# Node update: relu and residual of four of ten columns go from VectorE to GpSimd

## The chip, the cores and the metric

The kernel runs on one core of a Trainium2 chip. The metric is device time in microseconds (us), the median of several runs. Engines are named as in the profile: PE is TensorE's matmul and PEld its weight load, DVE is VectorE, ACT is ScalarE, POOL is GpSimd, SP is SyncE (here it only issues transfers). L1808 is line 1808 of the kernel.

## What is computed

Two layers of a graph network over 50,000 nodes of 128 features and 50,000 edges. Each layer normalises the node rows, passes messages along the edges, sums them by node, and adds the result to the node row. The change touches only the end of the second layer, which is cut here to what matters:

```python
out_emb = jnp.where((deg > 0)[:, None], 0.5 * x + 0.5 * agg, x)   # x: normalised rows
y = jax.nn.relu(out_emb @ Wl + bl)
return x_before + y                                               # x_before: rows ahead of the norm
```

## The kernel before

The program runs in stages, one after the other: opening, nodes_in, attention, messages, nodes_out. The last stage, `nodes_out`, is the node update. It goes over the nodes in chunks of 1280: 128 partitions by NC = 10 columns, where a column holds the 128 features of one node in each partition. There are 39 full chunks and a short one of 80 nodes at the end. Ten buffers of each kind (NB_OUT) let ten chunks be under way.

Each engine has its own instruction stream, in the order of the code, and waits on semaphores.

- SP loads a chunk's message sums into `no_total` (L1773) and its node rows into `no_x` (L1775; for the first ten chunks the stage before has done that), and stores `no_x` to the output (L1778) once DVE has counted `res_done`. It issues the loads of chunk c+8, then waits for chunk c, then issues the store of chunk c.
- ACT writes the normalised rows to `no_mixed` (L1853), one column at a time, and copies the transposed tiles from PSUM (L1846, up to three columns at a time).
- DVE does `scales` (L1818, L1821: small factors), `mix` (L1791: one scalar_tensor_tensor for each column, `no_mixed` = `no_total` x factor + `no_mixed`), `finish` (L1800: matmul result in PSUM plus bias, into `no_total`, three columns at a time, in four groups of 3, 3, 3 and 1) and `settle` (L1808: one scalar_tensor_tensor over the whole chunk, `no_x` = max(`no_total`, 0) + `no_x`).
- PE transposes `no_mixed` (L1889) and multiplies it with Wl (L1880).
- POOL has nothing to do in this stage. In the stages before it issues indirect transfers.

DVE's order in one turn of its loop is: `settle` of chunk c; then for g = 0 to 3: `mix` group g of chunk c+2, `scales` of chunk c+4 (at g = 0), `finish` group g of chunk c+1. The counters that tie the engines together are `mixed_done`, `turn_done`, `turn_kept`, `mul_done`, `y_done` (one count for each `finish`) and `res_done`.

Of the kernel before, what the change touches and what calls it, by code (L numbers as in the profile page):

```python
# [21 lines left out]
ALU = mybir.AluOpType  # L22
# [6 lines left out]
D = 128  # L29
# [19 lines left out]
NC = 10  # L49
NB = 5  # L50
NB_OUT = 10
NCHUNKS = N // (P * NC)
TAIL = N - NCHUNKS * P * NC
NGROUP = 3
NGROUPS = -(-NC // NGROUP)
# [20 lines left out]
def wait_apart(eng, past, sem, value):  # L76


    wait_past(eng, sem, value)
    if not isinstance(value, int):  # L80
        eng.sem_inc(past, 1)
# [23 lines left out]
def uses(buf, buffers):  # L105

    return len(range(buf, NCHUNKS + 1, buffers))
# [1641 lines left out]
def nodes_out(nc, m, k, ahead, pairs, sums, out):  # L1749


    x1, x_in = ahead.x1, ahead.x_in
# [5 lines left out]
    ps_y = [m.ps(f"no_ps_y{i}") for i in range(2)]  # L1758
    sum_in = m.sems("no_sum_landed", NB_OUT)
    stored = m.sems("no_stored", NB_OUT)  # L1760
    biased, norm_done = m.sem("no_biased"), m.sem("no_norm_done")
    step, mixed_done, turn_done, turn_kept, mul_done, y_done, res_done = (
        m.sem("no_step"), m.sem("no_mixed_done"), m.sem("no_turn_done"), m.sem("no_turn_kept"),
        m.sem("no_mul_done"), m.sem("no_y_done"), m.sem("no_res_done"))
    with nc.Block(no_gpsimd_drain=True) as block:
        @block.sync
        def _(sp):
            def body(now, *ahead):
                coming = ahead[-1]
                if coming:  # L1770
                    p, n = coming.parts, coming.tiles
                    wait_apart(sp, k.sp_past, stored[coming.buf], 16 * coming.turn)
                    sp.dma_start(total[coming.buf][0:p, 0:n, :], coming.rows(sums, slice(0, AGG))).then_inc(sum_in[coming.buf], 16)  # L1773
                    if not (isinstance(coming.c, int) and coming.c < NB_OUT):
                        sp.dma_start(x1[coming.buf][0:p, 0:n, :], coming.rows(pairs, slice(0, HW))).then_inc(x_in[coming.buf], 16)  # L1775
                if now:
                    wait_apart(sp, k.sp_past, res_done, now.c + 1)
                    sp.dma_start(now.rows(out, slice(0, D)), x1[now.buf][0:now.parts, 0:now.tiles, 0:D]).then_inc(stored[now.buf], 16)  # L1778

            node_chunks(sp, body, lead=NB_OUT - 2, buffers=NB_OUT)  # L1780
            for h in range(NB_OUT):
                wait_apart(sp, k.sp_past, stored[h], 16 * uses(h, NB_OUT))

        @block.vector
        def _(v):
            def mix(ch, g):

                p, s = ch.parts, small[ch.buf]
                q, b, j0, n = ch.group(g)
                for j in range(j0, j0 + n):  # L1790
                    ins = v.scalar_tensor_tensor(out=mixed[ch.buf][0:p, j, :], in0=total[ch.buf][0:p, j, 0:D],  # L1791
                                                 scalar=s[0:p, 3, j:j + 1], in1=mixed[ch.buf][0:p, j, :], op0=ALU.mult,
                                                 op1=ALU.add)
                ins.then_inc(mixed_done, 1)

            def finish(ch, g):

                q, b, j, n = ch.group(g)
                v.wait_ge(mul_done, q + 1)  # L1799
                v.tensor_tensor(total[ch.buf][0:ch.parts, j:j + n, 0:D],  # L1800
                                ps_y[b][0:ch.parts, 0:n * D].rearrange("p (j f) -> p j f", j=n),
                                k.bl[0:ch.parts, :].unsqueeze(1).to_broadcast([ch.parts, n, D]), op=ALU.add).then_inc(y_done, 1)

            def settle(ch):

                x = x1[ch.buf][0:ch.parts, 0:ch.tiles, 0:D]
                v.wait_ge(y_done, ch.c * NGROUPS + ch.groups())
                v.scalar_tensor_tensor(out=x, in0=total[ch.buf][0:ch.parts, 0:ch.tiles, 0:D], scalar=0.0, in1=x,  # L1808
                                       op0=ALU.max, op1=ALU.add).then_inc(res_done, 1)

            def scales(ch, part):

                p, n, s, a, x = ch.parts, ch.tiles, small[ch.buf], total[ch.buf], x1[ch.buf]
                if part == 0:
                    v.wait_ge(sum_in[ch.buf], 16 * (ch.turn + 1))  # L1815
                    v.wait_ge(x_in[ch.buf], 16 * (ch.turn + Ahead.PIECES))  # L1816
                    wait_past(v, norm_done, ch.c - (NB_OUT - 1))
                    v.scalar_tensor_tensor(out=s[0:p, 4:6, 0:n], in0=a[0:p, 0:n, D + 1].unsqueeze(1).to_broadcast([p, 2, n]),  # L1818
                                           scalar=0.5, in1=x[0:p, 0:n, D:HW].rearrange("p j two -> p two j"),
                                           op0=ALU.max, op1=ALU.mult).then_inc(biased, 1)  # L1820
                    v.reciprocal(s[0:p, 3, 0:n], a[0:p, 0:n, D]).then_inc(step, 1)  # L1821

            def body(prev, now, next_, soon, coming):

                if prev:
                    settle(prev)
                if next_:
                    v.wait_ge(norm_done, next_.c + 1)
                    v.wait_ge(step, next_.c + 1)  # L1829
                for g in range(NGROUPS):  # L1830
                    if next_ and g < next_.groups():
                        mix(next_, g)
                    if coming:
                        scales(coming, g)
                    if now and g < now.groups():
                        finish(now, g)
            node_chunks(v, body, lead=4, buffers=NB_OUT)

        @block.scalar
        def _(act):  # L1840
            def turn(ch, g):
                p = ch.parts
                q, b, j, n = ch.group(g)
                act.wait_ge(turn_done, q + 1)
                wait_past(act, mul_done, q - 1)
                act.activation(turned[b][:, 0:n, 0:p], ps_t[b][:, 0:n * P].rearrange("p (j f) -> p j f", j=n)[:, :, 0:p],  # L1846
                               ACT.Copy).then_inc(turn_kept, 1)

            def norm(ch, g):
                p, s = ch.parts, small[ch.buf]  # L1850
                q, b, j0, n = ch.group(g)
                for j in range(j0, j0 + n):
                    ins = act.activation(mixed[ch.buf][0:p, j, :], x1[ch.buf][0:p, j, 0:D], ACT.Relu,  # L1853
                                         bias=s[0:p, 5, j:j + 1], scale=s[0:p, 4, j:j + 1])
                if g == ch.groups() - 1:
                    ins.then_inc(norm_done, 1)

            def body(now, _1, soon):
                if soon:
                    act.wait_ge(biased, soon.c + 1)  # L1860

                    wait_past(act, turn_done, (soon.c - (NB_OUT - 1)) * NGROUPS)
                for g in range(NGROUPS):
                    if now and g < now.groups():
                        turn(now, g)
                    if soon and g < soon.groups():
                        norm(soon, g)

            node_chunks(act, body, lead=2, buffers=NB_OUT)

        @block.tensor
        def _(pe):
            def multiply(ch, g):
                p = ch.parts
                q, b, j, n = ch.group(g)
                pe.wait_ge(turn_kept, q + 1)
                wait_past(pe, y_done, q - 1)
                for i in range(n):
                    y = ps_y[b][0:p, i * D:(i + 1) * D]
                    ins = pe.matmul(y, turned[b][:, i, 0:p], k.wl[:, :], start=True, stop=True)  # L1880
                ins.then_inc(mul_done, 1)

            def turn_over(ch, g):
                p = ch.parts
                q, b, j, n = ch.group(g)
                pe.wait_ge(mixed_done, q + 1)
                wait_past(pe, turn_kept, q - 1)
                for i in range(n):
                    ins = pe.transpose(ps_t[b][:, i * P:i * P + p], mixed[ch.buf][0:p, j + i, :], k.ident[0:p, 0:p])  # L1889
                ins.then_inc(turn_done, 1)  # L1890

            def body(now, next_):

                if not now:
                    turn_over(next_, 0)
                    return
                for g in range(now.groups()):
                    if g + 1 < now.groups():
                        turn_over(now, g + 1)
                    elif next_:  # L1900
                        turn_over(next_, 0)
                    multiply(now, g)

            node_chunks(pe, body, lead=1, buffers=NB_OUT)
# [63 lines left out]
```

## Time and profile before

| what | value |
|---|---|
| runs | 3119.20, 3124.67, 3116.59 us; median 3119.2 us |
| profiled execution | 3122.65 us, span 3120.9 us |
| DVE busy over the span | 1942.1 us (62%) |
| POOL busy over the span | 2166.0 us (69%), none of it in the last stage |
| last stage | from 2871 us to the end of the span |

The span is the time between the first and the last instruction of the trace. A row of a timeline gives the start in us, the duration in us, the engine, the line, the operation, what it writes and reads, the shape, how many instructions are merged in the row, and in brackets the idle time ahead of it and what ended it. "busy (x)" is busy time with the number of instructions.

### The profile page before, as it was taken

The numbers are of one execution on the slowest core, as the hardware profiler recorded it, in microseconds if no ns is written. First come the engines' busy times: TensorE is split into PE (matmuls) and PEld (weight loads), VectorE is DVE, ScalarE is ACT, GpSimd is POOL, SyncE is SP. The second block draws the span as 40 slices with busy tenths as digits, with TensorE's granted clock in tenths as the row PEclk, the third lists the DMA queues.
The fourth block names the chain that finished last, engine by engine and source line by source line (L and its number), as shares of the span: only waits on it lengthen the run. The fifth ranks groups of instructions, "written<-read, shape, count | busy, mean of one in ns | idle before, by whom it ended". The sixth has DMA issues, their size and how long they took to land. (4 is left out here: it accounts for less than half of the span.)

```text
span 3120.9 us, 35990 instructions
## 1 busy us (share of the span) xinstructions
PE 1297.3 (42%) x8254; PEld 1190.2 (38%) x8254; DVE 1942.1 (62%) x5782; ACT 1195.2 (38%) x2708; POOL 2166.0 (69%) x1973
## 2 busy tenths in 40 slices
PE   5777777412122221222234343344334433430766
PEld 5777777412111211122234333233333323320655
DVE  7666667687777767676757454445444443530999
ACT  5766666434333433333322211121122112111887
POOL 6776667677777777777778888888888888874000
PEclk9888878556555655556566666666566656665999
DMA  7888887534434443444333333333334444424996
GB/s 231 312 287 283 287 279 276 179 132 163 137 131 134 166 132 130 131 142 147 107 95 60 62 61 62 63 61 61 62 61 73 80 81 79 81 35 92 294 335 211
DMA packets 332502, 452.00 MB, mean 145 GB/s; under 512 B 43206, under 2 KB 272128, under 8 KB 327390
## 3 DMA queue, kind: packets, MB, share of 16 engines
q1 hardware_dynamic: 216542, 312.63, 29.2%
q0 software_dynamic: 113088, 137.57, 21.9%
q10 hardware_dynamic: 2752, 0.60, 0.1%
q14 instruction: 93, 0.76, 0.1%
q8 instruction: 27, 0.44, 0.1%
HBM read 209.19 MB, written 261.01 MB: 151 GB/s over the span
## 5 line engine op out<-in xcount | busy, mean ns | idle before, releaser
L1518 POOL DMA_INDIRECT sums<-me_out,me_to x392 | 634.2, 1618 | 150.4 <-issue 110.3
L705 POOL DMA_INDIRECT dst_rows<-in_x_dram,in_dst_at x392 | 373.2, 952 | 171.2 <-issue 113.9
L1510 POOL DMA_INDIRECT me_prod<-node_pairs,me_at x392 | 389.8, 995 | 121.5 <-issue 118.5
L1114 POOL DMA_INDIRECT node_pairs<-at_out,put_at x392 | 388.1, 990 | 119.4 <-issue 119.1
L282 POOL DMA_INDIRECT at_src<-by_src,src_at x392 | 374.7, 956 | 134.8 <-issue 118.5
L1400 PE MATMUL at_ps_t<-ident,at_h 128*128 128x128 f32 x392 | 102.0, 404 | 758.8 <-ACT at_h L1373 666.4
L1400 PEld LDWEIGHTS at_ps_t<-ident,at_h 128*128 128x128 f32 x392 | 72.1, 212 | 775.1 <-ACT at_h L1373 774.7
L1726 PE MATMUL me_ps_q<-w_dst,me_turned 128*128 128x128 f32 x784 | 141.7, 345 | 362.6 <-DVE me_prod L1641 362.6
L1582 DVE SCALAR_TENSOR_TENSOR me_same<-me_ps_r,me_keys,upto 128x128 f32<-128x128 f32 x392 | 115.3, 348 | 270.3 <-PE me_ps_r L1702 270.3
L1726 PEld LDWEIGHTS me_ps_q<-w_dst,me_turned 128*128 128x128 f32 x784 | 130.6, 254 | 372.4 <-issue 367.2
L1737 PE MATMUL me_ps_v<-me_msg,me_same 128*128 128x130 f32 x784 | 172.2, 351 | 202.4 <-DVE me_msg L1654 202.4
L1737 PEld LDWEIGHTS me_ps_v<-me_msg,me_same 128*128 128x128 f32 x784 | 149.1, 261 | 210.5 <-issue 180.1
L1635 DVE TENSOR_TENSOR me_to<-me_to_f,me_spill 128x14 int32<-128x14 f32 x28 | 4.9, 174 | 328.1 <-DMA sums<-me_out,me_to 328.0
L1853 ACT ACTIVATE no_mixed<-no_x,no_small 128x128 f32<-128x128 f32 x391 | 165.7, 486 | 70.0 <-DVE no_small L1818 70.0
L1677 ACT ACTIVATE me_turned<-me_ps_t 128x512 f32<-128x512 f32 x112 | 60.9, 544 | 316.9 <-PE me_ps_t L1715 316.7
L985 PE MATMUL ps_a<-proj,turned 128*128 128x132 f32 (+1 forms) x782 | 178.5, 315 | 7.6 <-DVE pair_rows L853 5.3
L986 PE MATMUL ps_b<-w_src,turned 128*128 128x128 f32 (+1 forms) x782 | 172.0, 307 | 0.0
L1281 DVE TENSOR_TENSOR at_out<-at_ps_p,b 128x512 f32<-128x512 f32 x112 | 67.4, 623 | 165.3 <-PE at_ps_p L1410 165.3
L1683 ACT ACTIVATE me_held<-me_logit,b 128x14 f32<-128x14 f32 x28 | 7.7, 276 | 421.4 <-DVE me_logit L1648 421.4
L922 ACT ACTIVATE src_rows<-pair_rows,small 128x128 f32<-128x128 f32 x391 | 166.4, 488 | 0.5 <-DVE small L840 0.5
L1373 ACT ACTIVATE at_h<-at_out,at_small 128x128 f32<-128x128 f32 x392 | 153.8, 479 | 26.7 <-DVE at_small L1259 26.7
L1689 ACT ACTIVATE me_out<-me_ps_v 128x390 f32<-128x390 f32 (+1 forms) x140 | 66.5, 475 | 241.2 <-PE me_ps_v L1739 194.8
(258 smaller groups left out, 4567.5 us busy)
## 6 DMA issues: line engine op xcount, KB each, us to landing
node_pairs<-pair_rows SPq DMA_DIRECT2D x39, 1300.0 KB, 7.6
at_dst<-by_dst SPq DMA_DIRECT2D x28, 924.0 KB, 8.5
by_src<-src_rows SPq DMA_DIRECT2D x39, 660.0 KB, 4.7
by_dst<-dst_rows SPq DMA_DIRECT2D x39, 660.0 KB, 8.7
sums<-blank SPq DMA_DIRECT2D x28, 910.0 KB, 6.4
no_total<-sums SPq DMA_DIRECT2D x39, 650.0 KB, 7.1
h_rev<-at_h SPq DMA_DIRECT2D x28, 896.0 KB, 3.8
me_h<-h_rev SPq DMA_DIRECT2D x196, 128.0 KB, 2.1
```

Source lines behind the costliest of these rows:

```text
L282: pool.indirect_dma_start(self.rows[b][:, j, :], None, by_src[:, :], bass.IndirectOffsetOnAxis(self.at[b][:, j:j + 1], 0)).then_inc(self.p ...
L705: pool.indirect_dma_start(dst_rows[coming.buf][:, j, 0:D], None, x[:, :], bass.IndirectOffsetOnAxis(dst_at[coming.buf][:, j:j + 1], 0)).th ...
L922: ins = act.activation(src_rows[node.buf][0:p, j, 0:D], pair_rows[node.buf][0:p, j, 0:D], ACT.Relu, bias=s[0:p, 7, j:j + 1], scale=s[0:p, ...
L985: pe.matmul(ps_a[b][0:p, i * XT:(i + 1) * XT], turned[b][:, i, 0:p], k.proj[:, 0:XT], start=True, stop=True)
L986: ins = pe.matmul(ps_b[b][0:p, i * D:(i + 1) * D], turned[b][:, i, 0:p], k.w1_src[:, :], start=True, stop=True)
L1114: pool.indirect_dma_start(pairs[:, :], bass.IndirectOffsetOnAxis(put_at[b][:, j:j + 1], 0), out_rows[b][:, j, :], None, bounds_check=N - 1 ...
L1400: ins = pe.transpose(ps_t[:, i * P:(i + 1) * P], h_rows[b][:, EC - 1 - (j + i), :], k.ident[:, :])
L1510: pool.indirect_dma_start(prod[b][:, j, :], None, halves[:, :], bass.IndirectOffsetOnAxis(at_in[b][:, j:j + 1], 0)).then_inc(picked[b], 16)
L1518: pool.indirect_dma_start(sums[:, :], bass.IndirectOffsetOnAxis(at_out[b][:, i:i + 1], 0), out[b][:, i, :], None, compute_op=ALU.add).then ...
L1726: ins = pe.matmul(ps_q[g % 2][:, i * D:(i + 1) * D], turned[g % 2][:, i, :], k.w1_dst[:, :], start=True, stop=True)
L1737: ins = pe.matmul(into, same[b][:, j + i, :], msg[:, j + i, :], start=True, stop=not two)
L1853: ins = act.activation(mixed[ch.buf][0:p, j, :], x1[ch.buf][0:p, j, 0:D], ACT.Relu, bias=s[0:p, 5, j:j + 1], scale=s[0:p, 4, j:j + 1])
```

## The change

GpSimd gets a program in this stage. For every full chunk it waits until all four `finish` groups of the chunk are done, takes the maximum with zero of the last four columns of `no_total` in place (a tensor_scalar, 128 x 512 elements), waits for its own result, and adds those columns to `no_x` (a tensor_tensor, 128 x 512). VectorE's `settle` covers the first six columns (SETTLED = 2 x NGROUP = 6) and waits for the first two `finish` groups only. SP's store of a full chunk waits for both engines. The short chunk at the end is left to VectorE.

```diff
+    rest_cut, rest_done = m.sem("no_rest_cut"), m.sem("no_rest_done")
+    SETTLED = 2 * NGROUP
...
                 if now:
                     wait_apart(sp, k.sp_past, res_done, now.c + 1)
+                    if now.tiles == NC:
+                        wait_apart(sp, k.sp_past, rest_done, now.c + 1)
                     sp.dma_start(now.rows(out, slice(0, D)), ...)
...
+        @block.gpsimd
+        def _(pool):
+            def body(now):
+                if now.tiles < NC:
+                    return
+                x = x1[now.buf][:, SETTLED:NC, 0:D]
+                wait_apart(pool, k.pool_past, y_done, now.c * NGROUPS + NGROUPS)
+                y = total[now.buf][:, SETTLED:NC, 0:D]
+                pool.tensor_scalar(y, y, 0.0, None, op0=ALU.max).then_inc(rest_cut, 1)
+                wait_apart(pool, k.pool_past, rest_cut, now.c + 1)
+                pool.tensor_tensor(x, y, x, op=ALU.add).then_inc(rest_done, 1)
+
+            node_chunks(pool, body, lead=0, buffers=NB_OUT)
...
             def settle(ch):
-                x = x1[ch.buf][0:ch.parts, 0:ch.tiles, 0:D]
-                v.wait_ge(y_done, ch.c * NGROUPS + ch.groups())
-                v.scalar_tensor_tensor(out=x, in0=total[ch.buf][0:ch.parts, 0:ch.tiles, 0:D], ...
+                n = min(ch.tiles, SETTLED)
+                x = x1[ch.buf][0:ch.parts, 0:n, 0:D]
+                v.wait_ge(y_done, ch.c * NGROUPS + min(ch.groups(), SETTLED // NGROUP))
+                v.scalar_tensor_tensor(out=x, in0=total[ch.buf][0:ch.parts, 0:n, 0:D], ...
```

## Rows read from the trace of the kernel before

**Rows 1.** The stage in windows: busy time and count by engine, PEclk, DMA share, GB/s.
```profile
2950.00:3000.00 50.00, 34.38 (x256) 29.10 (x256) 49.69 (x142) 44.49 (x120) 0.00 (x0) 1.00 1.06 328
...
3050.00:3100.00 50.00, 34.45 (x257) 29.18 (x258) 49.69 (x143) 44.35 (x119) 0.00 (x0) 1.00 0.73 229
```

**Rows 2.** Timeline of DVE, one turn of its loop.
```profile
2986.34 1.49 DVE L1808 SCALAR_TENSOR_TENSOR no_x<-no_total,no_x 128x1280 f32<-128x1280 f32 x1
2987.75 0.87 DVE L1791 SCALAR_TENSOR_TENSOR no_mixed<-no_total,no_small,no_mixed 128x128 f32<-128x128 f32 x3
2988.54 0.19 DVE L1818 SCALAR_TENSOR_TENSOR no_small<-no_total,no_x 128x20 f32<-128x20 f32 x1
2988.64 0.21 DVE L1821 RECIPROCAL no_small<-no_total 128x10 f32<-128x10 f32 x1
2988.77 0.50 DVE L1800 TENSOR_TENSOR no_total<-no_ps_y,bl 128x384 f32<-128x384 f32 x1
2989.19 0.87 DVE L1791 SCALAR_TENSOR_TENSOR no_mixed<-no_total,no_small,no_mixed 128x128 f32<-128x128 f32 x3
2989.97 0.55 DVE L1800 TENSOR_TENSOR no_total<-no_ps_y,bl 128x384 f32<-128x384 f32 x1
2990.44 0.87 DVE L1791 SCALAR_TENSOR_TENSOR no_mixed<-no_total,no_small,no_mixed 128x128 f32<-128x128 f32 x3
...
2991.96 0.28 DVE L1800 TENSOR_TENSOR no_total<-no_ps_y,bl 128x128 f32<-128x128 f32 x1
2992.27 1.49 DVE L1808 SCALAR_TENSOR_TENSOR no_x<-no_total,no_x 128x1280 f32<-128x1280 f32 x1
```

**Rows 3.** Instructions on no_x: count, duration in ns (min/median/max), first and last start.
```profile
L1808 DVE SCALAR_TENSOR_TENSOR no_x<-no_total,no_x x40: 288/1493/1494, 2891.5 to 3116.4; 128x1280 f32<-128x1280 f32 x39, 80x128 f32<-80x128 f32 x1
```

**Rows 4.** POOL's groups by line and shape: busy us, mean ns, idle before.
```profile
L422 POOL TENSOR_SCALAR_AFFINE_SELECT ident<-ones 128x128 f32<-128x128 f32 x1 | 0.3, 292 | 1.7 <-DVE eps L439 1.7
...
L428 POOL IOTA trash<- 128x1 f32 x1 | 0.1, 121 | 0.0
```

**Rows 5.** POOL's scatter in the stage before: duration in ns (min/median/max).
```profile
L1518 POOL DMA_INDIRECT sums<-me_out,me_to x392: 1557/1586/2138, 1613.7 to 2867.8; - x196
```

**Rows 6.** Timeline of all engines, 2020.8 to 2023.5 us, stage of the messages.
```profile
2020.85 0.69 DVE L1644 SCALAR_TENSOR_TENSOR me_prod<-me_prod,w 128x512 f32<-128x512 f32 x1
2020.90 2.14 POOL L1518 DMA_INDIRECT sums<-me_out,me_to  x1 [0.31 <-issue]
...
2023.05 0.69 DVE L1641 TENSOR_TENSOR me_prod<-me_prod,me_ps_q 128x512 f32<-128x512 f32 x1 [0.18 <-PE me_ps_q L1726]
2023.34 1.58 POOL L1518 DMA_INDIRECT sums<-me_out,me_to  x1 [0.30 <-issue]
```

**Rows 7.** Timeline of all engines, 745.0 to 746.6 us, stage of the attention.
```profile
745.10 0.95 POOL L282 DMA_INDIRECT at_src<-by_src,src_at  x1 [0.30 <-issue]
745.65 0.39 DVE L1199 COPY score_in<-peak 128x4 f32<-128x4 f32 x1
...
745.78 0.50 DVE L1201 COPY part<-acc 128x128 f32<-128x128 f32 x1
```

**Rows 8.** DVE's copy at L1201: duration in ns (min/median/max).
```profile
L1201 DVE COPY part<-acc x28: 259/270/501, 580.8 to 1514.2; 128x128 f32<-128x128 f32 x28
```

**Rows 9.** Timeline of all engines, from 592.5 us, stage of the attention.
```profile
592.54 2.03 DVE L1236 TENSOR_TENSOR at_fades<-acc,at_held 128x1792 f32<-128x1792 f32 x1
593.28 0.95 POOL L282 DMA_INDIRECT at_src<-by_src,src_at  x1 [0.30 <-issue]
```

**Rows 10.** Timeline of SP, around the turn of Rows 2.
```profile
2994.01 0.57 SPq L1778 DMA_DIRECT2D out_dram<-no_x  x1
2994.85 3.31 SPq L1773 DMA_DIRECT2D no_total<-sums  x1
```

**Rows 11.** Transfers that write or read no_total, issue to landing.
```profile
DMA to landing us min/median/max: 5.1/7.1/12.8
```

**Rows 12.** Timeline of DVE, end of the span.
```profile
3114.73 1.49 DVE L1808 SCALAR_TENSOR_TENSOR no_x<-no_total,no_x 128x1280 f32<-128x1280 f32 x1
...
3116.45 0.29 DVE L1808 SCALAR_TENSOR_TENSOR no_x<-no_total,no_x 80x128 f32<-80x128 f32 x1
```

**Rows 13.** The busiest early window of transfers, columns as in Rows 1.
```profile
80.00:100.00 20.00, 14.34 (x123) 13.76 (x122) 10.29 (x47) 12.41 (x37) 13.86 (x15) 0.93 0.99 368
```

More of the change, by code:

```diff
@@ L1804, in settle @@
             def settle(ch):
-                x = x1[ch.buf][0:ch.parts, 0:ch.tiles, 0:D]
-                v.wait_ge(y_done, ch.c * NGROUPS + ch.groups())
-                v.scalar_tensor_tensor(out=x, in0=total[ch.buf][0:ch.parts, 0:ch.tiles, 0:D], scalar=0.0, in1=x,
+                n = min(ch.tiles, SETTLED)
+                x = x1[ch.buf][0:ch.parts, 0:n, 0:D]
+                v.wait_ge(y_done, ch.c * NGROUPS + min(ch.groups(), SETTLED // NGROUP))
+                v.scalar_tensor_tensor(out=x, in0=total[ch.buf][0:ch.parts, 0:n, 0:D], scalar=0.0, in1=x,
                                        op0=ALU.max, op1=ALU.add).then_inc(res_done, 1)
```

## Prediction

> **What bounds the kernel now.** The change lives in the last stage alone, so the windows of that stage come first. From 2950 to 3000 us DVE is busy 49.69 of 50 us, ACT 44.49, PE 34.38 at the full 2.4 GHz, and POOL has no instruction; the window that ends at 3100 us says the same with less traffic [rows 1]. So DVE paces the stage, with ACT 10% behind. The reader is to see the gap between those two: it is all that relieving DVE can return.
>
> The timeline of DVE comes next, one turn of its loop [rows 2]. From one `settle` to the next, 2986.34 to 2992.27 us, is 5.93 us; 39 full chunks make 231 us. In that turn `settle` holds DVE from 2986.34 to 2987.75 us, 1.41 us (it overlaps its successor by 0.08). Four kinds of instruction follow. `settle`, `mix` and L1818 read two SBUF tiles; `finish` reads PSUM and one SBUF tile, the reciprocal one SBUF tile. That distinction carries the forecast.
>
> **What is removed.** The row of L1808 gives both sizes of `settle` [rows 3]: 1493 ns for 1280 elements a partition, 288 ns for 128 (on 80 partitions). The slope is 1205/1152 = 1.046 ns, so four columns of 128 are worth 512 x 1.046 = 0.53 us. The edited wait returns a little more. Now `settle` starts 0.03 us after the last `finish` has ended (2991.96 + 0.28 = 2992.24, then 2992.27), because it waits for that very result; other neighbours overlap by 0.08 (2989.97 + 0.55 = 2990.52, then 2990.44) [rows 2]. Waiting for the second group, long done, takes 0.11 us off. Saved on DVE: 0.64 us a chunk, period 5.29 us if nothing else changes.
>
> **What is added on POOL.** The trace has no tensor_scalar or tensor_tensor on POOL. The nearest rows are a one-input operation over 128 elements, 292 ns, and a one-column operation, 121 ns [rows 4]: 121 ns fixed and 171/127 = 1.35 ns an element. The tensor_scalar over 512 then streams 0.69 us and takes 0.81. The tensor_tensor reads twice as many elements: it streams between 0.69 us (second input free) and 1.38 (each input at that rate); I take 1.04, half way, having no row for two inputs. Both together are 1.97 us of POOL a chunk, so POOL is far from being the bound itself. Its queue holds nothing else in this stage, so its two waits (`y_done`, its own `rest_cut`) delay nobody there.
>
> **What it costs DVE.** This is the open price. Below, nothing; above, DVE stands still for all POOL time: 0.81 + 0.12 + 1.38 = 2.31 us a chunk. Three places in the trace bear on which end is nearer. A scatter on POOL takes 1586 ns as a rule and 2138 at most [rows 5]. The long one starts at 2020.90 us, 0.05 us into L1644 on DVE, a scalar_tensor_tensor with two SBUF tiles, and is 0.56 us longer than its neighbour; L1644 had 0.64 us to go. The neighbour at 2023.34 starts inside L1641, which reads PSUM and one tile, and takes its usual 1.58 [rows 6]. So POOL stood until DVE's instruction was over. The reverse is there too: three copies of DVE, from 745.65 to 745.78 us, end no sooner than POOL's instruction of 745.10 + 0.95 = 746.05, and the last takes 0.50 us where 0.27 is usual [rows 7, 8]. Against it, POOL's gather at 593.28 us starts inside a tensor_tensor with two SBUF tiles and is not lengthened at all [rows 9]. But `settle` and `mix` have the form of L1644, so I take the price near the upper end: DVE stands while POOL streams, 0.69 + 1.04 = 1.73 us a chunk, with 1.38 (both at the one-input rate) and 2.31 as its ends.
>
> The Trainium skill, SBUF — State Buffer, section Who interferes with whom, says that a VectorE instruction with two SBUF inputs contends with a GpSimd instruction that reads SBUF, and that whichever starts first has the shared ports for its whole instruction. By that rule the full price is due, and the change loses; without it the sum would be the third case below. The gather inside L1236 is not a case of it by the page, which excepts GpSimd instructions that only write; no row here has a POOL tensor operation to settle it.
>
> The same skill, GPSIMD Engine Reference, Performance versus the Vector engine, gives 4497 ns for a two-input add of 2048 elements, an estimate of 1.12 us for 512. With 0.81 for the other operation the standstill would be 1.93 us, and the time some 8 us above my forecast.
>
> Is there cover? POOL's first operation becomes ready when the last `finish` ends, and by then `settle`, no longer held, is running. POOL gets its turn at the end of `settle`, and what follows on DVE is `mix` x3, 0.79 us without a PSUM instruction among them (2987.75 to 2988.54) [rows 2]. The tensor_tensor becomes ready after another hop and falls into the same `mix` run. So nothing hides it in this case. Late next is everything behind `mix` on DVE: transposes, ACT's copies, matmuls, `finish`.
>
> **What moves on SP.** The store of chunk c now also waits for POOL, some 2 us after `settle`. Behind it in SP's queue are the two loads of chunk c+9. Those start 0.84 us after the store was issued [rows 10] and are needed at `scales` of c+9, five turns or 29.6 us after the `scales` of their own turn; that `scales`, at 2994.47 us one turn after the one shown, is about level with the load at 2994.85. With a landing of 12.8 us at most [rows 11] some 16 us of slack are left, so the later store costs nothing. If the slack were gone, a late load would hold DVE at `scales`.
>
> **The end.** The last full `settle` starts at 3114.73 us, the short one ends at 3116.74 [rows 12]. POOL would start the last four columns near 3115.6 and end near 3117.6, against 3116.2 for that chunk's `settle` now: about 1.4 us more, once.
>
> **Sum of the likeliest case.** Per chunk +1.73 - 0.64 = +1.09 us; times 39 = +42.5; with the end, +44. The profiled execution of 3122.65 becomes 3167; it lies 3.45 us above the median, so on the median's scale 3119.2 + 44 = 3163 us. Its own range: 1.38 gives +0.74 x 39 = 29, 2.31 gives +1.67 x 39 = 65, with the end 3149 to 3186.
>
> **Rivals.**
>
> *DVE's stream is not broken.* POOL waits as in rows 6, but back-to-back DVE instructions keep the ports, and POOL comes in only where DVE reads at most one SBUF tile. First place: reciprocal and `finish`, 2988.64 to 2989.19, 0.55 us [rows 2]; the first operation outlasts it by 0.69 to 0.81 - 0.55 = 0.14 to 0.26. Second place: the next `finish`, 2989.97 to 2990.44, 0.47 us; the second operation outlasts it by 1.04 - 0.47 = 0.57 (0.22 to 1.03 over its bounds). Held 0.77 us, net +0.13 a chunk, +5 in all and +1 for the end: 3125 us, over the bounds 3108 to 3146. For it: in the trace POOL is the one that waits through a whole scalar_tensor_tensor. Against: the copies of rows 7 show that DVE can be the one.
>
> *No exclusion* (the other side). Rows 9 would be the pattern, and POOL runs beside DVE unhindered. DVE's period falls to 5.29 us. It decides if POOL's reads cost DVE less than 0.64 us a chunk. ACT's floor is 44.49/50 x 5.93 = 5.28 us [rows 1], so no more can come. Transfers move 328 GB/s x 5.93 us = 1.945 MB a chunk; at 5.29 us that is 368 GB/s, as much as the busiest window of 20 us anywhere that I found [rows 13], so part may go there. Full gain: -0.64 x 39 + 1 = -24, 3095 us; if the transfers can't speed up at all, 3119.
>
> *Something dearer.* A hand-over cost at each change of turn, or slower POOL operations than the rows let expect: above 3186 us.
>
> **How the numbers follow.** DVE held by POOL 0.53, DVE's stream unbroken 0.25, no exclusion 0.15, dearer 0.07. The forecast is the first, 3163 us. The range 3108 to 3186 takes nearly all of the first two (0.51 and 0.25) and a few parts in a hundred of the third; left out are two thirds of the third and the dearer case, about 0.2. A measurement of this kernel tells 0.3% (9.4 us) from no change; the three runs lie within 0.26% of each other. Slower (above 3128.6): 0.53 + 0.09 of the second + 0.06 of the dearer and of its edge = 0.68. Within 0.3%: 0.13 of the second and 0.03 of the third, 0.16. Faster: 0.12 of the third, 0.03 of the second, and 0.01 for what I don't see, 0.16.
>
> **What the profile after would show.** Right: L1808 over 128x768 at about 0.96 us, DVE's period near 7.0 us, single `mix` instructions of 1 us and more (0.35 now) standing beside POOL's operations, L1800 unchanged at 0.55, POOL's two groups at 0.8 and 1.2 us. Second case: POOL's operations stretched, `mix` barely, period near 6.1. Third: every DVE duration as now and a period under 5.5, ACT or transfers near full. Wrong above all would make it a POOL operation that streams beside `mix` without either growing.

## The result

The changed kernel takes 3138.95 us (median of 6 runs, 3133.14 to 3144.95) against 3120.08 us before (6 runs): a ratio of 1.0064, 95% interval 1.005 to 1.0078 (estimated from all the runs; the two medians alone give 1.0060). It is slower, as forecast, but by 19 us (16 to 24 over the interval) where 44 were forecast. The measured time lies inside the stated range, but below the likeliest case's own range of 3149 to 3186 us: it is inside because the range was widened for the case of an unbroken DVE stream, and that is not what happened. In the kernel after, `settle` stands on L1827, `mix` on L1809, `finish` on L1818, GpSimd's relu on L1796 and its addition on L1798.

The windows of the last stage after the change, with the columns of [rows 1]:

```profile
2950.00:3000.00 50.00, 32.43 (x233) 27.59 (x231) 50.00 (x130) 41.43 (x108) 26.30 (x16) 0.97 1.02 304
```

DVE is still the full one, but gets through 130 instructions in 50 us instead of 142, and ACT's busy time and the transfers fall with it. The time is lost on DVE. DVE's timeline, one turn, answers to [rows 2]:

```profile
2988.85 0.94 DVE L1827 SCALAR_TENSOR_TENSOR no_x<-no_total,no_x 128x768 f32<-128x768 f32 x1
2989.72 1.22 DVE L1809 SCALAR_TENSOR_TENSOR no_mixed<-no_total,no_small,no_mixed 128x128 f32<-128x128 f32 x3
...
2991.09 0.50 DVE L1818 TENSOR_TENSOR no_total<-no_ps_y,bl 128x384 f32<-128x384 f32 x1
2991.51 1.76 DVE L1809 SCALAR_TENSOR_TENSOR no_mixed<-no_total,no_small,no_mixed 128x128 f32<-128x128 f32 x3
2993.19 0.55 DVE L1818 TENSOR_TENSOR no_total<-no_ps_y,bl 128x384 f32<-128x384 f32 x1
2993.66 0.87 DVE L1809 SCALAR_TENSOR_TENSOR no_mixed<-no_total,no_small,no_mixed 128x128 f32<-128x128 f32 x3
...
2995.37 0.95 DVE L1827 SCALAR_TENSOR_TENSOR no_x<-no_total,no_x 128x768 f32<-128x768 f32 x1
```

POOL's timeline over the same stretch:

```profile
2989.13 2.01 POOL L1796 TENSOR_SCALAR no_total<-no_total 128x512 f32<-128x512 f32 x1 [3.05 <-DVE no_total L1818]
2991.32 1.27 POOL L1798 TENSOR_TENSOR no_x<-no_total,no_x 128x512 f32<-128x512 f32 x1 [0.18 <-POOL no_total L1796]
```

And DVE's timeline in three narrow windows, where single `mix` instructions show:

```profile
2989.72 0.69 DVE L1809 SCALAR_TENSOR_TENSOR no_mixed<-no_total,no_small,no_mixed 128x128 f32<-128x128 f32 x1
...
2990.34 0.34 DVE L1809 SCALAR_TENSOR_TENSOR no_mixed<-no_total,no_small,no_mixed 128x128 f32<-128x128 f32 x1
...
2991.51 1.24 DVE L1809 SCALAR_TENSOR_TENSOR no_mixed<-no_total,no_small,no_mixed 128x128 f32<-128x128 f32 x1
```

Three things are to be seen. The turn is 2995.37 - 2988.85 = 6.52 us, 0.59 more than before. All of the growth sits in two `mix` instructions, each the first after something of POOL's: the group of three that takes 0.87 us undisturbed takes 1.22 (+0.35) beside the relu and 1.76 (+0.89) beside the addition; `finish` keeps its 0.55 and 0.50. And the second `mix`, at 2990.34 us, takes its usual 0.34 while POOL's relu, started at 2989.13, runs on until 2991.14: DVE is held for a part of POOL's instruction, not for all of it.

So a turn gains 0.35 + 0.89 = 1.24 us and loses 0.64 or 0.65. From the first `settle` to the short one at the end there are 244.6 us instead of 224.9 [rows 3], and from there to the end of the span 7.2 instead of 4.5. The row of `settle` after the change (count, duration in ns as min/median/max, first and last start):

```profile
L1827 DVE SCALAR_TENSOR_TENSOR no_x<-no_total,no_x x40: 384/948/954, 2885.5 to 3130.1; 128x768 f32<-128x768 f32 x39, 80x128 f32<-80x128 f32 x1
```

### The profile page after: what moved, and what is told of

Its sections match the earlier page's. It is cut to its first block and busy times, and to the rows that moved or that the text cites. A ratio compares the mean times of both kernels' runs of the same rounds, so it can differ in the third digit from the quotient of the medians.

```text
span 3137.3 us, 36192 instructions
## 1 busy us (share of the span) xinstructions
PE 1297.5 (41%) x8254; PEld 1190.9 (38%) x8254; DVE 1961.7 (63%) x5782; ACT 1200.8 (38%) x2708; POOL 2290.2 (73%) x2051
## 5 line engine op out<-in xcount | busy, mean ns | idle before, releaser
L1796 POOL TENSOR_SCALAR no_total<-no_total 128x512 f32<-128x512 f32 x39 | 80.6, 2067 | 133.9 <-DVE no_total L1818 133.9
```

## The experiments

The theory after the result (theory 1): a GpSimd operation holds DVE's two-tile instructions only while it reads SBUF, and DVE's instruction that is already running goes first. Rivals: it holds them for its whole instruction (2), at a fixed price for each operation (3), or through the later stores. All ratios are to the kernel before in the same job, with 95% intervals.

**The saving alone.** GpSimd's program is taken out.

```diff
-        @block.gpsimd
...
-                    if now.tiles == NC:
-                        wait_apart(sp, k.sp_past, rest_done, now.c + 1)
```

> VectorE settles six columns, GpSimd does nothing, so the last four columns of each full chunk stay without relu and residual. It prices the saving by itself. Every theory: the turn of VectorE's loop falls from 5.93 to 5.29 us, the time by 39 x 0.64 = 25 us, to about 0.992 of before. If ACT (5.28 us a turn) or the transfers (368 GB/s needed) come in the way, less: 0.992 to 1.0.

Measured 0.9919 (0.9898 to 0.9941). The windows, then two neighbouring `settle` (here L1811) on DVE:

```profile
2950.00:3000.00 50.00, 38.67 (x288) 32.63 (x289) 50.00 (x161) 49.71 (x133) 0.00 (x0) 1.00 1.07 332
```
```profile
2988.22 0.96 DVE L1811 SCALAR_TENSOR_TENSOR no_x<-no_total,no_x 128x768 f32<-128x768 f32 x1
...
2993.50 0.96 DVE L1811 SCALAR_TENSOR_TENSOR no_x<-no_total,no_x 128x768 f32<-128x768 f32 x1
```

The turn is 5.28 us: the saving is 0.65 us, as worked out. DVE is still full and ACT is now full too (49.71 of 50): DVE's remaining work and ACT's floor meet at the same turn, so hardly more can come from relieving DVE.

**Each half alone, and writes alone.** The relu without the addition; the addition without the relu; two fills in place of both.

```diff
-                pool.tensor_scalar(y, y, 0.0, None, op0=ALU.max).then_inc(rest_cut, 1)
-                wait_apart(pool, k.pool_past, rest_cut, now.c + 1)
-                pool.tensor_tensor(x, y, x, op=ALU.add).then_inc(rest_done, 1)
+                pool.tensor_scalar(y, y, 0.0, None, op0=ALU.max).then_inc(rest_done, 1)    # first kernel
...
+                pool.tensor_tensor(x, y, x, op=ALU.add).then_inc(rest_done, 1)             # second kernel
...
+                pool.memset(y, 0.0).then_inc(rest_cut, 1)                                  # third: y is a tile of its own
+                wait_apart(pool, k.pool_past, rest_cut, now.c + 1)
+                pool.memset(y, 1.0).then_inc(rest_done, 1)
+                wait_apart(pool, k.pool_past, rest_done, now.c + 1)
```

> GpSimd does the relu alone, so the residual of the last four columns is left out. Theory 1 (a GpSimd operation holds VectorE's two-tile instructions only while it reads, 0.35 us for these 512 elements): 39 x (0.35 - 0.64) = -11 us, ratio 0.9964, one mix in ten lengthened to 0.69 us. Theory 2 (it holds them for the whole instruction, 0.81 us or more by the prediction, 1.35 us by the changed kernel): +7 to +28 us, 1.002 to 1.009. Theory 3 (a fixed price for each GpSimd operation, half of the 1.24 us seen): 0 us.

> GpSimd does the addition alone, so the relu of the last four columns is left out. It now becomes ready where the relu did, under settle, and meets mix without the finish that hid 0.2 us of it. Theory 1: held 0.85 us (1024 reads) to 1.08 us (0.89 and the lost cover), 39 x (+0.2 to +0.44) = +8 to +17 us, 1.003 to 1.0055. Theory 2: whole instruction of 1.27 us, +25 us, 1.008. Theory 3: 0.62 us, 0 us.

> In place of relu and addition GpSimd fills a tile of its own twice (memset, 128x512 each), at the same places and with the same waits: it writes and reads nothing; the last four columns stay without relu and residual. Theory 1: no mix is lengthened, -25 us as without GpSimd, 0.992. Theory 2 and theory 3 (any GpSimd operation holds VectorE): mix lengthened as in the changed kernel, around 0 to +20 us. If the later store is what costs, it shows here too: above 0.992 with no mix lengthened.

Measured: relu alone 0.9964 (0.9951 to 0.9977), addition alone 1.0037 (1.0026 to 1.0049), writes alone 0.9921 (0.9896 to 0.9946). Theory 1 gave 0.9964, 1.003 to 1.0055 and 0.992; the other two miss all three. (Its 0.35 us for the relu came from the trace of the changed kernel.) The later store, which the writes kept, costs nothing there. In the changed kernel the store comes later still; there DVE is busy 50.00 of 50 us and only `mix` grows, so DVE waits for no late load. On DVE's timelines the first `mix` group after `settle` reads, with the relu, with the addition and with the writes:

```profile
2990.21 1.22 DVE L1807 SCALAR_TENSOR_TENSOR no_mixed<-no_total,no_small,no_mixed 128x128 f32<-128x128 f32 x3
```
```profile
2988.37 1.89 DVE L1807 SCALAR_TENSOR_TENSOR no_mixed<-no_total,no_small,no_mixed 128x128 f32<-128x128 f32 x3
```
```profile
2992.14 0.88 DVE L1811 SCALAR_TENSOR_TENSOR no_mixed<-no_total,no_small,no_mixed 128x128 f32<-128x128 f32 x3
```

And POOL's timelines, the relu alone and the two fills:

```profile
2989.62 2.02 POOL L1796 TENSOR_SCALAR no_total<-no_total 128x512 f32<-128x512 f32 x1 [3.60 <-DVE no_total L1816]
```
```profile
2991.52 0.53 POOL L1797 MEMSET no_scrap<- 128x512 f32 x1 [3.75 <-DVE no_total L1820]
2992.20 0.52 POOL L1799 MEMSET no_scrap<- 128x512 f32 x1 [0.15 <-POOL no_scrap L1797]
```

That is +0.35, +1.02 and nothing. The addition holds 1.02 us when it meets `mix` from its start; in the changed kernel it began under `finish` (2991.09 to 2991.59, POOL at 2991.32), which hid 0.13 us of it. The fills ran beside `settle` and `mix` and disturbed neither.

**Twice the relu's elements.**

```diff
-                pool.tensor_scalar(y, y, 0.0, None, op0=ALU.max).then_inc(rest_cut, 1)
-                wait_apart(pool, k.pool_past, rest_cut, now.c + 1)
-                pool.tensor_tensor(x, y, x, op=ALU.add).then_inc(rest_done, 1)
+                pool.tensor_scalar(scrap[:, :, :], scrap[:, :, :], 0.0, None, op0=ALU.max).then_inc(rest_done, 1)   # 128x1024
+                wait_apart(pool, k.pool_past, rest_done, now.c + 1)
...
```

> GpSimd does one relu of 128x1024 elements on a tile of its own for each full chunk, twice the elements of the relu alone, nothing else; the last four columns stay without relu and residual. It doubles the suspected cost. Held by reads, in proportion (0.35 us to 0.70 or, with a small lead-in, 0.78): 39 x (0.06 to 0.14) = +2 to +5 us, 1.001 to 1.002, one mix in ten near 1.1 us. A fixed price for each operation: 0.35 us as with 512, -11 us, 0.9964.

Measured 1.0004 (0.9991 to 1.0017), and a `mix` group of 1.65 us beside a relu of 3.30:

```profile
2991.27 3.30 POOL L1796 TENSOR_SCALAR no_scrap<-no_scrap 128x1024 f32<-128x1024 f32 x1 [2.75 <-DVE no_total L1819]
```
```profile
2991.86 1.65 DVE L1810 SCALAR_TENSOR_TENSOR no_mixed<-no_total,no_small,no_mixed 128x128 f32<-128x128 f32 x3
```

512 elements more hold DVE 1.65 - 1.22 = 0.43 us longer, 0.84 ns an element, while the instruction itself grows by 3.30 - 2.02 = 1.28 us, 2.5 ns an element. The price grows with the elements read, from 0.35 us for 512 to 0.78 for 1024, a third of what the instruction's duration grows by; a fixed price is out.

**The relu after `settle`.** Is the relu long because it waits for `settle`?

```diff
-                wait_apart(pool, k.pool_past, y_done, now.c * NGROUPS + NGROUPS)
+                wait_apart(pool, k.pool_past, res_done, now.c + 1)
```

> The whole computation; GpSimd's relu waits for VectorE's settle of the chunk (its count) and not for the last finish. In the changed kernel the relu starts under settle and takes 2.02 us. If 0.6 us of that is waiting for settle, it now takes 1.4 us, the addition falls on mix with no finish to hide 0.13 us of it, and the time is about 5 us above the changed kernel's, 1.0075 of before. If the relu takes 2.0 us by itself, the addition comes 0.7 us later, under the second finish, held 0.5 instead of 0.89 us: +8 us on before, 1.0026.

Measured 1.0064 (1.005 to 1.0077). POOL's timeline, then DVE's:

```profile
2987.92 1.68 POOL L1796 TENSOR_SCALAR no_total<-no_total 128x512 f32<-128x512 f32 x1 [3.39 <-DVE no_x L1827]
2989.78 1.39 POOL L1798 TENSOR_TENSOR no_x<-no_total,no_x 128x512 f32<-128x512 f32 x1 [0.18 <-POOL no_total L1796]
```
```profile
2987.64 1.22 DVE L1809 SCALAR_TENSOR_TENSOR no_mixed<-no_total,no_small,no_mixed 128x128 f32<-128x128 f32 x3
...
2989.43 1.89 DVE L1809 SCALAR_TENSOR_TENSOR no_mixed<-no_total,no_small,no_mixed 128x128 f32<-128x128 f32 x3
```

The relu loses 0.33 us of its 2.01, so part of its length was waiting for `settle`; the loss is less than the 0.6 expected. It still costs 0.35 though it now arrives inside a run of `mix`: POOL gets its turn between two instructions of DVE. The addition lost its cover and costs 1.02. From the first to the last `settle` the trace has 251.2 us against 244.6 in the changed kernel, the expected direction. The ratio excludes the 1.0026 of the other case, but can't tell the 5 us to the changed kernel apart.

**GpSimd's work put under `finish`.** Each POOL operation waits for a point of DVE's order after which DVE reads PSUM. `near` is counted by the second of three `mix`, so that POOL's start falls on the start of `finish`.

```diff
+                wait_apart(pool, k.pool_past, mixed_done, turn_of(NGROUPS, 1, NCHUNKS * NGROUPS + 1))
                 pool.tensor_scalar(...)                                   # relu, four columns
                 wait_apart(pool, k.pool_past, rest_cut, now.c + 1)
-                pool.tensor_tensor(x, y, x, op=ALU.add).then_inc(rest_done, 1)
+                for i in range(2):
+                    wait_apart(pool, k.pool_past, near, turn_of(2, i + 1, 2 * NCHUNKS))
+                    pool.tensor_tensor(...)                               # two columns each
...
+                    if n == NGROUP and g in (1, 2) and j == j0 + 1:       # in mix
+                        ins.then_inc(near, 1)
```

> The whole computation; GpSimd's work is put where VectorE reads PSUM: the relu waits for the first mix group of the same turn to be done (then finish of group 0 runs), the addition goes in two halves of two columns that are released by the second of three mixes of groups 1 and 2. Theory 1 (VectorE is held only where its own instruction reads two tiles while GpSimd reads): relu hidden, each half held 1.02/2 = 0.51 us against a finish of 0.47 us, 0.1 us left of each: 39 x (0.2 - 0.64) = -17 us, 0.9945. If GpSimd's starts miss the places by 0.2 us or more: 0.3 us left of each of the three, +10 us, 1.003. If the amount of GpSimd work alone counts: as the changed kernel, 1.0064.

Measured 0.9973 (0.9962 to 0.9984): the same GpSimd work, now faster than before, though less so than the 0.9945 expected. POOL, then DVE:

```profile
2986.31 1.49 POOL L1804 TENSOR_SCALAR no_total<-no_total 128x512 f32<-128x512 f32 x1 [2.20 <-DVE no_mixed L1820]
2988.15 0.76 POOL L1808 TENSOR_TENSOR no_x<-no_total,no_x 128x256 f32<-128x256 f32 x1 [0.35 <-POOL no_total L1804]
2989.23 0.73 POOL L1808 TENSOR_TENSOR no_x<-no_total,no_x 128x256 f32<-128x256 f32 x1 [0.33 <-DVE no_mixed L1820]
```
```profile
2986.69 0.90 DVE L1820 SCALAR_TENSOR_TENSOR no_mixed<-no_total,no_small,no_mixed 128x128 f32<-128x128 f32 x3
2987.52 0.55 DVE L1831 TENSOR_TENSOR no_total<-no_ps_y,bl 128x384 f32<-128x384 f32 x1
2987.98 1.33 DVE L1820 SCALAR_TENSOR_TENSOR no_mixed<-no_total,no_small,no_mixed 128x128 f32<-128x128 f32 x3
2989.24 0.54 DVE L1831 TENSOR_TENSOR no_total<-no_ps_y,bl 128x384 f32<-128x384 f32 x1
2989.71 0.40 DVE L1820 SCALAR_TENSOR_TENSOR no_mixed<-no_total,no_small,no_mixed 128x128 f32<-128x128 f32 x1
...
2990.24 0.94 DVE L1840 SCALAR_TENSOR_TENSOR no_x<-no_total,no_x 128x768 f32<-128x768 f32 x1
...
2996.09 0.94 DVE L1840 SCALAR_TENSOR_TENSOR no_x<-no_total,no_x 128x768 f32<-128x768 f32 x1
```

The relu under `finish` costs 0.03, the second addition 0.06. The first addition had to wait for the relu's 1.49 us, missed its `finish` (2987.52 to 2988.07) by 0.1 us and cost 0.46. The turn is 2996.09 - 2990.24 = 5.85 us, 0.67 less than in the changed kernel with the same operations on the same columns: that is what the placing is worth. Two versions are to mend the first addition: three columns, or four in pieces of one, two and one.

```diff
-    SETTLED = 2 * NGROUP
+    SETTLED = 7     # three columns; pieces (0, 1), (1, 2). The other version: 6; pieces (0, 1), (1, 2), (3, 1)
...
+                for first, n in pieces:      # only the piece of two waits for near (group 2)
+                    if first == 1:
+                        wait_apart(pool, k.pool_past, near, turn_of(1, 1, NCHUNKS))
+                    pool.tensor_tensor(part(x1, first, n), part(total, first, n), part(x1, first, n),
+                                       op=ALU.add).then_inc(rest_done, 1)
```

> The whole computation; GpSimd has three columns, settle seven. The relu waits for the first mix group of the turn, its addition of one column follows at once, that of two columns waits for the second mix of group 2. In the timed kernel with four columns the first addition came late, behind a relu of 1.49 us, and held a mix for 0.47 us. Theory 1: the shorter relu (1.2 us) lets the first addition fall into finish of group 1, the second into that of group 2: saved 0.40 + 0.11 us, 0.1 to 0.2 us left: 39 x -0.35 = -14 us, 0.9956, or 0.994 if the earlier start of the stage comes on top. If position does not matter: 3/4 of the changed kernel's loss, 1.005.

> The whole computation; four columns as in the change, the additions in pieces of one, two and one columns: the first right behind the relu, the second released by the second mix of group 2, the third right behind it. Theory 1: the first meets the end of finish of group 1 (0.15 us left over), the others finish of groups 2 and 3 (0.15 us left over together): 39 x (0.3 - 0.64) = -13 us, 0.9958, or 0.994 with the earlier start. If the first misses finish and holds mix for its whole 0.26 us and the third does too: 39 x (0.6 - 0.64) = -2 us, 0.9995.

Measured: three columns 3098.89 us, 0.9932 (0.9915 to 0.995); four in pieces 0.9966 (0.9952 to 0.9979). Three columns, POOL and DVE:

```profile
2987.89 1.17 POOL L1804 TENSOR_SCALAR no_total<-no_total 128x384 f32<-128x384 f32 x1 [2.33 <-DVE no_mixed L1822]
2989.24 0.46 POOL L1810 TENSOR_TENSOR no_x<-no_total,no_x 128x128 f32<-128x128 f32 x1 [0.18 <-POOL no_total L1804]
2990.29 0.73 POOL L1810 TENSOR_TENSOR no_x<-no_total,no_x 128x256 f32<-128x256 f32 x1 [0.60 <-DVE no_mixed L1822]
```
```profile
2985.82 1.08 DVE L1842 SCALAR_TENSOR_TENSOR no_x<-no_total,no_x 128x896 f32<-128x896 f32 x1
...
2988.26 0.86 DVE L1822 SCALAR_TENSOR_TENSOR no_mixed<-no_total,no_small,no_mixed 128x128 f32<-128x128 f32 x3
2989.05 0.54 DVE L1833 TENSOR_TENSOR no_total<-no_ps_y,bl 128x384 f32<-128x384 f32 x1
2989.51 0.86 DVE L1822 SCALAR_TENSOR_TENSOR no_mixed<-no_total,no_small,no_mixed 128x128 f32<-128x128 f32 x3
...
2990.77 0.40 DVE L1822 SCALAR_TENSOR_TENSOR no_mixed<-no_total,no_small,no_mixed 128x128 f32<-128x128 f32 x1
2991.29 1.07 DVE L1842 SCALAR_TENSOR_TENSOR no_x<-no_total,no_x 128x896 f32<-128x896 f32 x1
```

Only 0.06 us of POOL's work is left on DVE, and the turn is 5.47 us. This version beats both kernels. Its gain of 23 us is not all the placing's. The row of its `settle` reads:

```profile
L1842 DVE SCALAR_TENSOR_TENSOR no_x<-no_total,no_x x40: 286/1075/1272, 2882.5 to 3088.8; 128x896 f32<-128x896 f32 x39, 80x128 f32<-80x128 f32 x1
```

From the first `settle` to the end of the span (3095.5 us) that is 213 us, against 229 before, 16 us less; the rest goes with an earlier first `settle`, 9 us in its profile, for which no cause was shown. With four columns in pieces the first addition still missed its `finish`:

```profile
2990.00 0.46 POOL L1810 TENSOR_TENSOR no_x<-no_total,no_x 128x128 f32<-128x128 f32 x1 [0.18 <-POOL no_total L1804]
```
```profile
2989.99 1.13 DVE L1822 SCALAR_TENSOR_TENSOR no_mixed<-no_total,no_small,no_mixed 128x128 f32<-128x128 f32 x3
```

The group takes 1.13 us where 0.86 is usual, so the whole 0.26 us that was expected for a miss is due.

**One small operation.** The turns don't give the whole of some ratios: the turn of 5.85 us of the version put under `finish` makes 39 x -0.08 = -3 us, its median lies 7 below. In the profiles of kernels with a tensor operation of GpSimd the gathers of earlier stages were 5 to 8 ns shorter, and the last stage mostly began earlier.

```diff
+        @block.gpsimd          # added to the kernel before, in the last stage
+        def _(pool):
+            pool.memset(scrap[:, :], 1.0).then_inc(rest_cut, 1)
+            wait_apart(pool, k.pool_past, rest_cut, 1)
+            pool.tensor_scalar(scrap[:, :], scrap[:, :], 0.0, None, op0=ALU.max).then_inc(rest_cut, 1)
+            wait_apart(pool, k.pool_past, rest_cut, 2)
```

> The kernel before, with one small tensor_scalar of GpSimd (128x4 elements, a tile of its own) added in the last stage; the whole computation. In the profiles of the kernels whose GpSimd program has a tensor_scalar or tensor_tensor, the gathers of earlier stages take 944 to 947 ns instead of 952 and the last stage begins at 2860 to 2869 us instead of 2871.5 (before) and 2873.5 (without GpSimd). If the mere presence of the operation does that, the gathers take 944 to 947 ns here and the time falls by some 5 us, ratio 0.9984. If the earlier start is scatter between runs, gathers of 952 ns and 1.0000.

Measured 0.9991 (0.9975 to 1.0007), unclear. The gathers are 947 ns (median):

```profile
L705 POOL DMA_INDIRECT dst_rows<-in_x_dram,in_dst_at x392: 941/947/1212, 12.2 to 540.4; - x196
```

What it is worth in time stays open. The start of the last stage (its first load) does not go by the gathers: with four columns in pieces they took 944 ns and the stage still began at 2871.7 us; with the fills they took 952 ns, as before, and it began at 2866.7 us, inside the band that the expectation gave to kernels with a tensor operation.

## Why the prediction was right in its way and wrong in size

- **What bounds the stage:** right. DVE stayed the full engine. The kernel without GpSimd work took 5.28 us a turn; DVE's remaining work (5.29 forecast) and ACT's floor (5.28) lie too close to say which of the two ended it.
- **What is saved:** 0.64 us forecast, 0.65 measured.
- **That DVE is held, and where:** right. The two-tile `mix` stands still, `finish` does not; the later store costs nothing. The case named likeliest (POOL gets its turn between DVE's instructions) is what happened. The Trainium skill, SBUF — State Buffer, section Who interferes with whom, agrees on who contends: two SBUF inputs against a GpSimd instruction that reads (+0.35 and +1.02 us), not against one that only writes (the fills: nothing). It says that the first holds the ports for its whole instruction. Here the second `mix` ran at its usual 0.34 us with 0.8 us of the relu to go, so the measurement decides against that part of it.
- **What failed: the price of standing still**, 1.73 us a turn forecast, 1.24 measured. I took 1.35 ns an element from a one-input operation's duration [rows 4] and let DVE stand for as long as POOL streams. DVE stands for a first part of POOL's operation that grows with the elements it reads, 0.84 ns for each further element of one input: 0.35 us for the relu's 512 where 0.69 stood in the sum. That this part is the reading itself is the explanation that fits, since fills, which read nothing, hold nothing; no row shows the reads themselves. Yet the relu's own duration was 2.01 us, 1.49 where it did not wait for `settle`, and not 0.81: duration and price are two things. For the addition 1.04 stood in the sum; 1.02 is right without cover, but the half-way choice behind it had no row, so that hit is luck. The prediction's other estimate of the addition, 1.12 us, lies between that and its own duration, 1.27.
- **"So nothing hides it in this case":** wrong, by consequence. The relu took so long that the addition came one `finish` later than I had it, which hid 0.13 us.
- **The sum:** 39 x (1.24 - 0.65) = 23 us for the turns, and 2.7 at the end where 1.4 was forecast. The trace has 19.7 us from first to last `settle`, since the turns at both ends lack a part; the stage as a whole grew by 22.5 us, the medians by 18.9. In the profiled execution the first `settle` came 6 us earlier than before; of that no cause was shown.

## What to carry to other kernels

Work handed to GpSimd was not paid here by its duration but by what DVE did beside the first part of it: beside instructions with two SBUF tiles a one-input operation cost DVE 0.35 us for 512 elements and 0.78 for 1024; the same relu beside a PSUM instruction cost 0.03 us, and fills cost nothing. So first list DVE's instructions by their operands, then release GpSimd's pieces by a count that DVE gives just ahead of its PSUM instructions, cut to fit: the same idea lost 0.6% where it fell and won 0.7% with three columns, placed, of which 0.5% is the stage itself. And take the price of contention from the lengthened neighbour, not from the duration of the one that disturbs.

## What the runs showed of the hardware that was not expected

- A one-input GpSimd operation took 2.5 ns for each further element, of which it held DVE 0.84. The addition of 512 elements was shorter (1.27 us, begun under `finish`) than the relu of the same 512 (1.49 us in the version placed under `finish`).
- Two fills of 128x512 by GpSimd took 0.53 us each and did not disturb DVE.
- GpSimd's gathers in earlier stages went from 952 ns to 944 to 947 ns in every kernel that has a GpSimd tensor operation in the last stage, and stayed at 952 without one or with fills alone. The cause was not looked for.
